# First layer's output normalised on GpSimd and transposed at a step's end, shorter masked copies, complement on ScalarE, two query buffers

**Profiler page.** One profiled execution on the slowest core, in us unless ns is written; L12 is line 12 of the kernel. 1 busy time (PEld: TensorE's weight loads), 2 busy tenths in 40 slices (PEclk: granted clock), 3 DMA queues, 4 the chain that ended last, 5 costly groups with the idle time before them and its releaser, 6 DMA issues. The chain is left out here.

```text
span 1153.5 us, 27759 instructions
## 1 busy us (share of the span) xinstructions
PE 957.8 (83%) x9176; PEld 757.9 (66%) x9176; DVE 805.3 (70%) x1459; ACT 576.6 (50%) x1172; POOL 579.1 (50%) x679
## 2 busy tenths in 40 slices
PE   3677787788724799999999999999984799999996
PEld 2677777777612466666666666676663588888776
DVE  3689999999642466666666666666753967777775
ACT  1455555555311266667766766667772213332222
POOL 4666667666355555555555555555201533333333
PEclk9799999999955699999999999999996799999999
DMA  4100110100015877777777766777601100000001
GB/s 124 33 25 17 32 32 16 32 24 8 16 43 127 215 172 171 180 182 177 165 183 175 168 175 171 167 176 182 152 4 52 43 5 21 21 20 19 18 19 32
DMA packets 88739, 103.68 MB, mean 90 GB/s; under 512 B 33586, under 2 KB 81780, under 8 KB 85492
## 3 DMA queue, kind: packets, MB, share of 16 engines
q1 hardware_dynamic: 88676, 102.87, 36.1%
HBM read 74.81 MB, written 27.87 MB: 89 GB/s over the span
## 5 line engine op out<-in xcount | busy, mean ns | idle before, releaser
L895 DVE TENSOR_REDUCE nm<-bank 112x1 bf16<-112x375 f32 (+1 forms) x352 | 243.5, 723 | 112.2 <-PE bank L804 112.0
L931 ACT ACTIVATE PT<-bank 128x448 f32<-128x448 f32 x384 | 205.3, 545 | 146.9 <-PE bank L817 144.3
L804 PE MATMUL bank<-KS,QS 126*112 126x375 bf16 x512 | 141.8, 338 | 10.8 <-ACT mT L956 5.2
L817 PEld LDWEIGHTS bank<-QS,KS 127*128 127x128 bf16 x1536 | 109.7, 98 | 59.1 <-ACT PT L931 10.9
L817 PE MATMUL bank<-QS,KS 127*128 127x112 bf16 x1536 | 139.3, 213 | 8.4 <-DMA QS<-mT 5.4
L1313 POOL TENSOR_TENSOR hT<-h,hT 128x448 fp32r<-128x448 f32 x64 | 81.7, 1310 | 128.5 <-DVE hT L123 128.5
L1278 ACT ACTIVATE h<-bank,b 128x448 f32<-128x448 f32 x64 | 40.7, 636 | 123.7 <-PE bank L1153 119.6
L130 PEld LDWEIGHTS bank<-w,hT 128*112 128x112 f32 x768 | 94.5, 177 | 8.5 <-issue 6.0
L130 PE MATMUL bank<-w,hT 128*112 128x256 f32 x768 | 98.9, 285 | 1.4 <-POOL hT L1313 1.4
L782 PE MATMUL bank<-PT,V 128*17 128x112 f32 x3072 | 98.5, 261 | 0.2 <-ACT aT L936 0.2
L1019 POOL TENSOR_TENSOR xres<-x,b_rows 112x256 f32 (+1 forms) x32 | 23.2, 726 | 148.2 <-DVE x L912 148.2
(11 more groups left out here) (161 smaller groups left out, 2032.8 us busy)
## 6 DMA issues: line engine op xcount, KB each, us to landing
k_parts<-kp SPq DMA_DIRECT2D x32, 562.5 KB, 5.0
KS<-k_parts SPq DMA_DIRECT2D x32, 562.5 KB, 5.3
KS<-k_parts SPq DMA_DIRECT2D x32, 375.0 KB, 5.9
ctxK<-in_ctxT SPq DMA_DIRECT2D x32, 187.5 KB, 2.8
KS<-k_parts SPq DMA_DIRECT2D x32, 187.5 KB, 6.0
ctxV<-in_ctxT SPq DMA_DIRECT2D x32, 187.5 KB, 3.9
q_parts<-qp SPq DMA_DIRECT2D x16, 336.0 KB, 4.4
QS<-q_parts SPq DMA_DIRECT2D x32, 168.0 KB, 5.6
```

The source lines that it names most:

```text
L804: mm = pe.matmul(mx_bank[bank_of(g, h - first)][0:S, 0:SC], QS[kk][jj][0:SHIFT_ROW, h, :], KS[kk][jj][0:SHIFT_ROW, h, :], start=True, stop ...
L817: mm = pe.matmul(st_bank[slot % 2][:, i * S:(i + 1) * S], KS[k][j][:, u * 4 + i, CHUNK[c]:CHUNK[c] + 128], QS[k][j][:, u * 4 + i, :], star ...
L895: dve.tensor_reduce(nm[:, first:first + n], src, AX.X, ALU.max, negate=True).then_inc(s["max_done"], 1)
L931: act.activation(PT[(j * SLOTS + slot) % RING][:, :], st_bank[slot % 2][:, 0:W], ACT.Exp).then_inc(s["pt_done"], 1)
```

**Starting point.**

- time, median of 3: 1153.76 us (1153.56 to 1155.13)
- the profiled execution: its time, its span: 1155.42 us, 1153.5 us
- first layer's steady steps, from 60 to 300 us of the span, by halves: VectorE busy: 111.08 and 110.80 of 120 us
- TensorE matmul busy there: 94.89 and 96.11
- GpSimd busy there: 81.00 and 81.55
- ScalarE busy there: 68.49 and 67.47
- granted TensorE clock there: 0.99
- granted clock, whole span: 0.942

**Task.**

```python
u = x @ W_in.T
v, q, lg = jnp.split(u, 3, axis=-1)
q = silu(q); f = sigmoid(lg); k = 1.0 - f; g = log_sigmoid(lg)
# per head, over time:  S = exp(g_t)[:, None] * S + k_t[:, None] * v_t[None, :];  o_t = q_t @ S
gate = sigmoid(x @ W_g1.T @ W_g2.T)
o = o * gate
o = (o - mean(o)) * rsqrt(var(o) + 1e-5) * ln_w
x = layernorm(x + o @ W_out.T)          # "x1" below
x = layernorm(x + cross_attention(x, ctx))
x = layernorm(x + ffn(x))
```

**Change tried.** The masked copies of each level take only the columns that the level's mask can reach. kk = 1 - f moves from GpSimd to ScalarE, ahead of dec. qq gets a second buffer, so that its write waits for the hats of the group before the last. The normalisation to x1 moves from VectorE to GpSimd, behind the hats of its step, with the add to xres behind it; r1 waits for it. TensorE transposes x1 at the end of its step, where it stood between two levels of scores, and ScalarE copies the transposed tile at the head of its next step.

```diff
@@ -131,6 +131,16 @@
     return mm
 
 
+REACHED = [(64, 1, 112, 48), (32, 1, 112, 80), (16, 3, 32, 16), (8, 7, 16, 8), (0, 1, 112, 112)]
+
+
+def reached(a, level):
+
+    first, n, stride, length = REACHED[level]
+    a = a.rearrange("p (g t) -> p g t", g=SEG)[:, :, first:first + length]
+    return a if n == 1 else bass.AP(tensor=a.tensor, offset=a.offset, ap=[list(a.ap[0]), list(a.ap[1]), [stride, n], list(a.ap[2])])
+
+
 def gla_phase(nc, m, ctx, io):
     def sb(name, shape, dt=F32):
         return ctx.enter_context(nc.sbuf_tensor(name, shape, dt))
@@ -156,7 +166,7 @@
     lp = ex
     sg = sb("sg", [128, 2, W])
     kk = sb("kk", [128, SEG, S])
-    qq = sb("qq", [128, SEG, S])
+    qq = [sb(f"qq{k}", [128, SEG, S]) for k in range(2)]
     cum = sb("cum", [128, SEG, S])
     dist = sb("dist", [128, LEVELS, SEG, S])
     dec = sb("dec", [128, LEVELS + 1, SEG, S])
@@ -181,7 +191,7 @@
     names = ("keep_here w_here w_in_high w_in_low w_g1_high w_g1_low x_high x_low zeroed hats_zeroed lnw_folded q_ps lg_ps v_ps g1_ps gate_ps a_ps o_ps onT_ps att_ps x1T_ps "
              "pre_lg pre_q e_done l_done f_done k_done q_done cum_done dist_done dec_done hats_done a_masked "
              "gpre_done gex_done glog_done gate_done v_sb g1_sb og_done st_done mv_done lnv_done rstd_done on_done "
-             "onT_sb r1_done x1_done x1T_sb x1_kept").split()
+             "onT_sb r1_done x1_done x1T_sb").split()
     s = {n: sem("g_" + n) for n in names}
     xT_in = [sem(f"g_xT_in{k}") for k in range(2)]
     xr_in = [sem(f"g_xr_in{k}") for k in range(2)]
@@ -245,7 +255,7 @@
                 def transpose_x1():
 
                     pe.wait_ge(s["x1_done"], g - 1)
-                    after(pe, s["v_sb"], g + 1 if there(g, N) else N)
+                    after(pe, s["v_sb"], g + 2 if there(n, N) else N)
                     for e in range(KE):
                         for b in range(2):
                             mm = pe.transpose(v_bank[:, (e * 2 + b) * S:(e * 2 + b + 1) * S], x1[k][:, b, e * 128:(e + 1) * 128],
@@ -255,16 +265,12 @@
 
                     pe.wait_ge(s["hats_done"], g + 1)
                     for l in range(LEVELS):
-                        if l == LEVELS - 1 and there(g - 2, N):
-                            transpose_x1()
                         turn = g * LEVELS + l
                         after(pe, s["a_masked"], turn - 1)
                         for j in range(SEG):
                             mm = pe.matmul(a_bank[(k * LEVELS + l) % 2][0:S, j * S:(j + 1) * S], kh[k][:, l, j, :], qh[k][:, l, j, :],
                                            start=True, stop=True)
                         mm.then_inc(s["a_ps"], 1)
-                elif there(g - 2, N):
-                    transpose_x1()
                 if isinstance(g, int) and g == -1:
                     pe.wait_ge(s["w_g1_low"], 1)
                     pe.wait_ge(s["w_here"], WTS)
@@ -275,7 +281,10 @@
                         mm = product(pe, g1_bank[:, 0:GT], [w[:, e, :] for w in w_g1p], [x[:, e, :] for x in xp[nk]], e == 0, e == KE - 1)
                     mm.then_inc(s["g1_ps"], 1)
 
-                    after(pe, s["x1T_sb"], n - 2)
+                    if there(g + 2, N):
+                        pe.wait_ge(s["e_done"], g + 3)
+                    else:
+                        pe.wait_ge(s["x1T_sb"], n - 3)
                     after(pe, s["v_sb"], n)
                     for b in range(2):
                         for e in range(KE):
@@ -318,6 +327,8 @@
                             mm = pe.matmul(gate_bank[0:S, b * E:(b + 1) * E], onT[:, e, b * S:(b + 1) * S], w_out[:, e, :],
                                            start=(e == 0), stop=(e == KE - 1))
                     mm.then_inc(s["att_ps"], 1)
+                if there(g - 2, N):
+                    transpose_x1()
             steps(pe, -2, 2, N - 2, N + 2, step)
 
         @block.vector
@@ -352,14 +363,6 @@
                         for b in range(2):
                             ts = dve.tensor_scalar(on[:, b, :], og[:, b, :], mv[:, 0, b, 0:1], rstd[:, 0, b:b + 1], ALU.subtract, ALU.mult)
                         ts.then_inc(s["on_done"], 1)
-                    if there(g - 2, N):
-                        dve.wait_ge(s["rstd_done"], g)
-                        after(dve, s["x1T_ps"], g - 3)
-                        after(dve, s["x1_kept"], g - 3)
-                        for b in range(2):
-                            ts = dve.tensor_scalar(x1[k][:, b, :], r1[:, b, :], mv[:, 1, b, 0:1], rstd[:, 1, b:b + 1], ALU.subtract, ALU.mult)
-                        ts.then_inc(s["x1_done"], 1)
-
                 if there(g - 1, N):
 
                     dve.wait_ge(s["o_ps"], g)
@@ -369,6 +372,7 @@
 
                     dve.wait_ge(s["att_ps"], g - 1)
                     dve.wait_ge(xr_in[k], half * 16)
+                    after(dve, s["x1_done"], g - 2)
                     dve.tensor_tensor(r1[:, :, :].rearrange("p b e -> p (b e)"), gate_bank[0:S, :], xr[k][:, :, :].rearrange("p b e -> p (b e)"), ALU.add).then_inc(s["r1_done"], 1)
 
                 if there(g - 1, N):
@@ -406,7 +410,7 @@
                         if l == 0:
                             after(dve, s["o_ps"], g - 1)
                         apart(dve, m)
-                        dve.copy_predicated(aT[k][:, :], masks[:, l, :], a_bank[(k * LEVELS + l) % 2][0:S, 0:W]).then_inc(s["a_masked"], 1)
+                        dve.copy_predicated(reached(aT[k][:, :], l), reached(masks[:, l, :], l), reached(a_bank[(k * LEVELS + l) % 2][0:S, 0:W], l)).then_inc(s["a_masked"], 1)
                 else:
                     normalise()
                 if there(f, N):
@@ -418,8 +422,8 @@
                     dve.tensor_tensor_scan(cum[:, :, :].rearrange("p g s -> p (g s)"), keep[:, :], lp[:, 0, :], 0.0, ALU.mult, ALU.add).then_inc(s["cum_done"], 1)
 
                     dve.wait_ge(s["f_done"], f + 1)
-                    after(dve, s["hats_done"], f)
-                    dve.tensor_tensor(qq[:, :, :].rearrange("p g s -> p (g s)"), q_bank[:, 0:W], sg[:, 1, :], ALU.mult).then_inc(s["q_done"], 1)
+                    after(dve, s["hats_done"], f - 1)
+                    dve.tensor_tensor(qq[k][:, :, :].rearrange("p g s -> p (g s)"), q_bank[:, 0:W], sg[:, 1, :], ALU.mult).then_inc(s["q_done"], 1)
 
                     dve.wait_ge(s["cum_done"], f + 1)
                     after(dve, s["dec_done"], f)
@@ -446,6 +450,9 @@
 
             def step(g, half, k):
                 n, nk = g + 1, 1 - k
+                if there(g - 3, N):
+                    act.wait_ge(s["x1T_ps"], g - 2)
+                    act.activation(m.x1T[:, :, bass.ds((g - 3) * GT, GT)], v_bank[:, 0:W].rearrange("p (k n) -> p k n", k=KE), ACT.Copy).then_inc(s["x1T_sb"], 1)
                 if there(g - 1, N) or there(g - 2, N):
 
                     of = slice(kinds(g)[0], kinds(g)[-1] + 1)
@@ -468,9 +475,6 @@
                     after(act, s["k_done"], f)
                     after(act, s["q_done"], f)
                     act.activation(sg[:, :, :], lp[:, :, :], ACT.Exp, scale=-1.0).then_inc(s["f_done"], 1)
-                if there(g - 2, N):
-                    act.wait_ge(s["x1T_ps"], g - 1)
-                    act.activation(m.x1T[:, :, bass.ds((g - 2) * GT, GT)], v_bank[:, 0:W].rearrange("p (k n) -> p k n", k=KE), ACT.Copy).then_inc(s["x1T_sb"], 1)
                 if there(n, N):
                     act.wait_ge(s["g1_ps"], n + 1)
                     after(act, s["gate_ps"], n)
@@ -492,11 +496,14 @@
                     act.activation(gate[nk][:, :], gex[:, :], ACT.Exp, scale=-1.0).then_inc(s["gate_done"], 1)
                 if there(f, N):
 
+                    act.wait_ge(s["f_done"], f + 1)
+                    after(act, s["hats_done"], f)
+                    act.activation(kk[:, :, :].rearrange("p g s -> p (g s)"), sg[:, 0, :], ACT.Identity, bias=m.one[:, :], scale=-1.0).then_inc(s["k_done"], 1)
                     act.wait_ge(s["dist_done"], f + 1)
                     after(act, s["hats_done"], f)
                     act.activation(dec[:, 0:LEVELS, :, :], dist[:, :, :, :], ACT.Exp, scale=-1.0)
                     act.activation(dec[:, LEVELS, :, :], dist[:, LEVELS - 1, :, :], ACT.Exp).then_inc(s["dec_done"], 1)
-            steps(act, -2, 4, N - 2, N + 2, step)
+            steps(act, -2, 4, N - 2, N + 3, step)
 
         @block.gpsimd
         def _(pool):
@@ -521,16 +528,6 @@
             def step(g, half, k):
                 n, nk = g + 1, 1 - k
                 f = g + 2
-                if there(f, N):
-
-                    after(pool, s["hats_done"], f)
-                    pool.wait_ge(s["f_done"], f + 1)
-                    apart(pool, m)
-                    pool.tensor_scalar(kk[:, :, :].rearrange("p g s -> p (g s)"), sg[:, 0, :], -1.0, 1.0, ALU.mult, ALU.add).then_inc(s["k_done"], 1)
-                if there(g - 2, N):
-
-                    pool.wait_ge(s["x1_done"], g - 1)
```

(17 more changed lines are left out.)

**Forecast.** VectorE sets the 17.33 us first-layer step now; a ring through GpSimd's x1 would make it 26.9. Twelve steps add 115 us, end steps win 5, the clock adds 12: 1154 becomes 1276 us, range 1240 to 1305.

**Outcome.** The edit cost 11.6% of the run time.

| | before | after |
|---|---|---|
| time, median of 4 | 1153.66 us (1152.54 to 1155.13) | 1288.41 us (1285.77 to 1288.69) |
| ratio, 95% interval | | 1.1162 (1.1143 to 1.1181): slower |
| the profiled execution: its time, its span | 1155.42 us, 1153.5 us | 1288.31 us, 1286.4 us |
| ScalarE's last copy of the transposed x1, the end of the first layer | 328.7 us | 459.2 us |
| a steady step of the first layer, dist to dist, mean | 17.3 us | 28.7 us |

The first layer is 130.5 us longer, and the whole span 132.9 us. The second layer is as long as it was, within 1.1 us; what follows it is 3.4 us longer.

What follows compares the result with a forecast made beforehand.

Steps and rivals of the forecast that it cites:

- The ring: First layer's step: r1, rest of VectorE's step, dec, hats, x1, r1 run in sequence, 26.9 us, 9.6 more than now.
- a 2 us term: First layer, r1 to dist: about 2 us added because TensorE waits for x1 before projections and scores, then feeds VectorE.
- The sum: Whole kernel: 1154 + 115 - 5 + 12 = 1276 us, range 1240 to 1305; slower 0.96.
- end of dist to end of dec: First layer's step, from dist's end on VectorE to dec's end: 2.6 us, read from the profile before.
- hats: First layer's step, the hats behind dec: they end 7.5 us after dec ends.
- x1 to the start of r1: First layer, GpSimd: both halves of x1, 512 elements at L529's rate (1445 ns for 448), 1.8 us with gaps.
- r1 to the end of dist: First layer, VectorE's stretch of the step: 16.8 us now, about 15.0 after the change.
- The 1.5: First layer, VectorE: about 1.5 us a step off, as two-input operations GpSimd had slowed will mostly run alone.
- A lower clock: TensorE idling lowers its granted clock: 12 us added to the whole time, a guess.
- The copies: First layer, VectorE: five masked copies of 664 ns lose two fifths of their elements, saving 0.9 us a step.
- The forecast of the other side: GpSimd reaches x1 before r1 asks, no ring: 2.4 us off over 14 steps, 1120 us; faster was given 0.03.

**Why the prediction was right, and where its terms were off.**

The main cause. Normalising x1 on GpSimd was put behind the hats of its step, and two engines wait for it before they go on: VectorE before it may overwrite the one buffer of r1, TensorE before its transposes of x1, which stand in front of the projections. The hats need dec, dec needs dist, and dist is the last thing VectorE does in a step. Work that overlapped became a ring, and twelve steps went from 17.3 to 28.7 us: VectorE idled 141.6 us in 12 waits for x1. Shown three ways: with only the order on GpSimd changed, x1 ahead of the hats, the kernel took 1164.3 us where the change took 1288.4; with only x1's move done to the kernel before, it took 1295.5 us; with only x1's move undone, 1143.5 us, where the kernel before took 1154.0 on the same chip.

Step by step:

- The ring and its direction were forecast, with r1 as what waits. That TensorE is held as well was in the forecast as a 2 us term, not as a second closing. It is one: with two buffers of r1 VectorE no longer waited there, but 13.0 us at pre, and the kernel took 1288.9 us. With the transposes a step later besides, the first layer ended at 332.9 us of the span, where it ended at 459.2 after the change and at 328.7 before. That kernel's total was 1188.5 us, since its second layer, which was not edited, took 28.6 us more; why is open. A kernel with r1's wait as the only closing was not run.
- The sum was 1276 us, in its range of 1240 to 1305, and 12 us short. The ring was put at 26.9 us, with 12 us over twelve steps added for the clock, which makes 27.9; the mean measured is 28.7. Its parts, forecast and mean measured: end of dist to end of dec 2.6 and 2.64 us, hats 7.5 and 7.26, x1 to the start of r1 1.8 and 2.49, r1 to the end of dist 16.0 with the clock's share and 16.3. The mis-sized term is x1 on GpSimd, which over twelve steps is 8 us of the 12.
- That term came as near as it did by luck. It took the rate of kk, 1445 ns for 448 columns, from steps in which kk ran beside VectorE's scan. In the kernel with only x1 moved, kk ran on GpSimd without the scan beside it and took 564 ns, 1.3 ns a column; x1, whose mean and deviation are read from a column per row where kk has constants, took 1220 ns for 256, 4.8 ns a column. The undisturbed rate of kk would have put x1 at under 0.7 us a step. Which of the differences between the two operations makes x1 so much dearer was not tested.
- r1 to the end of dist was put at 15.0 us without the clock's share: 16.8, less 2.4 for the work taken away and 1.5 for operations that GpSimd had slowed, plus 2 for waiting on TensorE. It measured 15.59 to 17.21 us, 16.3 on average. The 1.5 holds: in one steady step of each kernel dist as a whole takes 4.35 us where it took 5.37, and the normalisation to on 0.72 where it took 1.29.
- A lower clock was a guess of 12 us and goes the right way. The granted clock fell from 0.99 in the steady steps to 0.82, 0.76 and 0.73 in three stretches from 60 to 400 us, after TensorE had stood still for 13 us of each step, and the 24 projections that follow the stand took 4.1 to 5.4 us where they took 3.0. What the clock costs in all was not measured apart, so that the guess fits is no proof of it; without it the sum is 1264 us, still in the range.
- The copies save what was forecast, 0.9 us a step, and a little more: the five take 2.34 us where they took 3.32.
- The forecast of the other side, 1120 us if x1 came in time, was too good. With x1 in time the kernel took 1164.3 us, because x1 is dearer on GpSimd than on VectorE even then (1909 ns a half beside VectorE's work and 1220 ns alone, where VectorE took 742 ns beside the hats) and GpSimd, 81 us busy in 120 before, was busy 94 to 98 us and fell behind in every second step: r1 waited for x1 there, and the projections for the split of x. The step that failed in that branch is taking VectorE's saved time as the step's.

The Trainium skill, page "SBUF — State Buffer", section "SBUF: two separate sides", says that VectorE and GpSimd share one pair of ports, held for a whole instruction, and that a VectorE operation with two inputs in SBUF competes for it with GpSimd's. The traces agree that the two compete. The first operation of dist, which has two such inputs, took 1.46 us behind GpSimd's add to xres in the kernel before and 0.41 us in the kernel after:

```profile
197.09 1.27 POOL L533 TENSOR_TENSOR xres<-x,bo_rows 112x512 f32 x1
197.19 1.46 DVE L434 TENSOR_TENSOR dist<-cum 128x256 f32<-128x256 f32 x1
```

They differ from the page on how long the loser waits. With x1 ahead of the hats one half of x1 took up to 4.45 us beside dist and 1.22 us alone, far longer than any one of VectorE's instructions there: GpSimd was held up through the whole row of them, and here the measurement decides.

**What to carry to other kernels.**

Before an operation is moved to an engine with idle time, write down what that engine does just before it in program order, what that waits for, and who waits for the operation: idle time is of use only if it lies at the right place in the order. If the answer leads back to the consumer, the move closes a ring over all engines, and one spare buffer opens it only if every in-order engine that waits for the result finds it done. Price the operation on its new engine by a row of the same form, scalars by column or constant, and beside the work that will run with it there. Look also whether the row you price by was itself held up: kk's 1445 ns were 564 ns without VectorE's scan beside it.

**What the hardware showed that was not expected.**

- GpSimd can lose far more than the other's instruction. With x1 ahead of the hats, one half of x1, 1.22 us alone, took up to 4.45 us while VectorE issued its short two-input operations one behind the other, each at its full speed (0.41 us for 256 columns, 0.35 for 192). The long halves ended 0.9 to 1.0 us after the last operation of dist, so GpSimd got little done as long as the row lasted. With x1 back on VectorE the low part of x on GpSimd, 1.13 us alone, took 3.45 us in five steps of thirteen, again 1.0 us past the end of dist.
- An edit of the first layer alone (27770 instructions executed where the others have 27752 to 27769) came with 28.6 and 32.5 us more in the second layer in the two profiled executions, twice as many bytes on an instruction queue (1.20 MB for 0.59 MB), and idle time of TensorE that nothing in the profile released. A total alone would have misread that experiment; the end of the edited layer did not.
